# A graph-attention layer on one core: one set of inverse roots per graph for two normalisations, and an addition moved from VectorE to GpSimd

**Profile.** One profiled execution on the slowest core, in us unless ns is written; L12 is line 12 of the kernel. 1 busy time (PEld: TensorE's weight loads), 2 busy tenths in 40 slices (PEclk: granted clock), 3 DMA queues, 4 the chain that ended last, 5 costly groups with the idle time before them and its releaser, 6 DMA issues.

```text
span 504.5 us, 15749 instructions
## 1 busy us (share of the span) xinstructions
PE 409.5 (81%) x6586; PEld 400.3 (79%) x6586; DVE 443.8 (88%) x701; ACT 442.4 (88%) x539; POOL 393.2 (78%) x234
## 2 busy tenths in 40 slices
PE   6928989699968998589867999679967999798730
PEld 6728989699958988588866999579967999698730
DVE  4386889998899989999799997999799998997895
ACT  2499699999999998999989999999989999999402
POOL 3189999999997698578987599669997699989601
PEclk9878989979987899799999799879998799899965
DMA  7581769337702753157512873147412062110021
GB/s 135 99 329 14 76 253 157 96 31 137 299 23 68 84 251 128 55 71 149 214 64 86 84 256 126 43 68 123 199 79 84 4 250 89 44 43 1 3 84 42
DMA packets 14899, 56.00 MB, mean 111 GB/s; under 512 B 1648, under 2 KB 2544, under 8 KB 10736
## 3 DMA queue, kind: packets, MB, share of 16 engines
q1 hardware_dynamic: 12656, 46.62, 24.5%
q0 software_dynamic: 2176, 8.39, 16.9%
HBM read 75.71 MB, written 4.46 MB: 159 GB/s over the span
## 4 chain that ended last, share of the span: by engine, by line
DVE 37%; ACT 20%; issue 18%; PE 13%; POOL 9%; DMA 1%; DVEq 1%; ACTq 0%; POOLq 0%
ACT g L616 16%; DVE g L746 10%; POOL g L392 7%; DVE sumg L750 6%; PE acc L517 5%; PE mps L538 4%; DVE xp L855 3%; ACT xn L650 3%; POOL rs L376 2%; PE fps L482 2%; DVE stats L899 2%; DVE agg L892 2%; DVE fps L922 2%; DVE stats L775 2%; DVE num L874 1%
## 5 line engine op out<-in xcount | busy, mean ns | idle before, releaser
L392 POOL TENSOR_SCALAR g<-s1bc,bigs 128x1024 uint8<-128x1024 f32 x164 | 331.3, 2020 | 45.3 <-PE acc L517 20.1
L616 ACT ACTIVATE g<-s1bc,bigs 128x1024 fp8e4<-128x1024 f32 x340 | 358.7, 1146 | 0.0
L517 PE MATMUL acc<-xp,g 128*128 128x102 bf16 x4096 | 218.9, 216 | 29.1 <-DVE g L746 11.0
L517 PEld LDWEIGHTS acc<-xp,g 128*128 128x128 fp8e4 x4096 | 212.7, 101 | 33.1 <-issue 32.2
L746 DVE TENSOR_TENSOR g<-g,mask 128x2048 uint32<-128x2048 uint32 x64 | 151.2, 2363 | 30.2 <-POOL g L392 17.7
L538 PE MATMUL mps<-xp,mask 128*128 128x136 bf16 x1536 | 118.6, 237 | 1.0 <-ACT mask L632 1.0
L538 PEld LDWEIGHTS mps<-xp,mask 128*128 128x128 fp8e4 x1536 | 113.4, 99 | 1.1 <-issue 1.1
L376 POOL TENSOR_TENSOR rs<-var,minus_half 128x8 f32<-128x8 f32 x16 | 39.9, 2497 | 50.2 <-DVE var L912 39.2
L750 DVE TENSOR_REDUCE sumg<-acc 128x272 f32<-128x816 f32 x64 | 63.9, 998 | 0.2
L452 PE MATMUL mps<-pack,adj 128*128 128x32 bf16 x512 | 15.5, 178 | 17.2 <-ACT mask L632 13.4
L452 PEld LDWEIGHTS mps<-pack,adj 128*128 128x128 fp8e4 x512 | 14.5, 98 | 18.7 <-issue 18.7
(11 more groups left out here) (75 smaller groups left out, 302.5 us busy)
## 6 DMA issues: line engine op xcount, KB each, us to landing
s1bc<-s_rows SPq DMA_DIRECT2D x32, 1024.0 KB, 6.6
adj<-in_adj_dram POOLq DMA_DIRECT2D x8, 1024.0 KB, 13.9
x_res<-in_x_dram SPq DMA_DIRECT2D x9, 512.0 KB, 4.0
x_ln<-in_x_dram SPq DMA_DIRECT2D x7, 512.0 KB, 6.5
out_dram<-x_res SPq DMA_DIRECT2D x7, 512.0 KB, 2.8
out_dram<-x_res SPq DMA_DIRECT2D x2, 256.0 KB, 2.0
s_rows<-sT SPq DMA_DIRECT2D x8, 32.0 KB, 3.2
w_sb<-in_L_gnn_W_dram SPq DMA_DIRECT2D x1, 64.0 KB, 3.8
```

The costliest lines, as they stand in the source:

```text
L392: pool.tensor_scalar(gu8[:, h % NG, j, :], s1bc[:, h, :], BIG, bigs2[p][:, j, h:h + 1], ALU.mult, ALU.add).then_inc(gen_pool, 1)
L517: last = nc.tensor.matmul(acc[h % 2][:, t, 0:CP].rearrange("p (a c) -> p a c", a=PARTS), g8[:, h % NG, j, t * P:(t + 1) * P], xp16[p][:, j ...
L616: nc.scalar.activation(g8[:, h % NG, j, :], s1, ACT.Relu, bias=bigs2[p][:, j, h:h + 1], scale=BIG, saturate=False).then_inc(gen_act, 1)
```

**Starting point.**

| | before |
|---|---|
| median of 3 runs | 506.64 us |
| profiled execution, its own time | 506.28 us |
| span in the profile | 504.5 us |
| TensorE matmul busy | 409.5 us (81%) |
| VectorE busy | 443.8 us (88%) |
| ScalarE busy | 442.4 us (88%) |
| GpSimd busy | 393.2 us (78%) |
| GpSimd, inverse roots (L376, 16 times) | 39.9 us, 2497 ns each; 50.2 us idle ahead of them, 39.2 of it ended by the variance of the output (L912) |

**Task.**

```python
h = jnp.maximum(_layernorm(x, axis=-1), 0.0)
...
Wh = (x @ W).reshape(Bx, Nx, H, HEAD_DIM)
s1 = jnp.einsum('bnhd,d->bnh', Wh, a1)
s2 = jnp.einsum('bnhd,d->bnh', Wh, a2)
e = s1[:, :, None, :] + s2[:, None, :, :] + edge_emb[edge_types]
e = jnp.where(e > 0, e, 0.2 * e)
e = jnp.where((adj == 0)[..., None], jnp.float32(-1000000000.0), e)
alpha = jax.nn.softmax(e, axis=2)
h = jnp.einsum('bijh,bjhd->bihd', alpha, Wh).reshape(Bx, Nx, OUT_F)
mu = jnp.mean(h, axis=-1, keepdims=True)
var = jnp.mean(jnp.square(h - mu), axis=-1, keepdims=True)
hn = (h - mu) * jax.lax.rsqrt(var + LN_EPS) * ln_gamma + ln_beta
return jax.nn.elu(hn)
...
x = x + _L0_gnn_ref(h, adj, adj, ...)
```

**Patch.** The two sets of roots that GpSimd took per graph (the output of b-1 in slot 2, the input of b+2 in slot 3) become one operation on twice as many elements, in slot 4. VectorE takes the statistics of the output in slot 2 rather than 1 and those of the input in slot 3 rather than 2, and writes both variances with one instruction. The addition of the two branches, 128 x 1088 elements in f32, leaves VectorE (slot 0) for GpSimd (start of slot 2). The last two graphs have no input ahead and keep roots of their own.

```diff
+        def out_shift(n):
+
+            if isinstance(n, int) and n >= Bn - 3:
+                return p_shift, n - (Bn - 3) + 1
+            return ln_shift, n + 4
...
-            def inverse_roots(n, half, roots, negated, done):
-                pool.tensor_tensor(rs[:, half, :], var[:, half, :], minus_half[:, :], ALU.pow).then_inc(roots, 1)
+            def inverse_roots(n, halves, roots, negated, done):
+                pool.tensor_tensor(rs[:, halves, :], var[:, halves, :], minus_half[:, halves, :], ALU.pow).then_inc(roots, 1)
...
+            def add_up(n, p):
+
+                pool.wait_ge(p_rho, n + 1)
+                pool.wait_ge(p_sub, n + 1)
+                pool.tensor_tensor(num[:, :, :].rearrange("p (t h) c -> p t (h c)", t=T),
+                                   num[:, :, :].rearrange("p (t h) c -> p t (h c)", t=T), summ[p][:, :, :],
+                                   ALU.add).then_inc(p_add, 1)
+
             def batch(b, p, front, post, ahead):
                 for h in range(H):
+                    if h == 2 and post:
+                        add_up(b - 1, 1 - p)
                     if h < H - 2:
                         gen(b, p, h + 2)
...
-                    if h == 2 and post:
-                        pool.wait_ge(p_var, b)
-                        inverse_roots(b - 1, 1, p_roots, p_neg, p_shift)
-                    if h == 3 and ahead:
+                    if h == 3 and not ahead:
+                        pool.wait_ge(p_var, b - (Bn - 3))
+                        inverse_roots(b - (Bn - 2), slice(1, 2), p_roots, p_neg, p_shift)
+                    if h == 4 and ahead:
                         pool.wait_ge(ln_var, b + 3)
-                        inverse_roots(b + 2, 0, ln_roots, ln_neg, ln_shift)
+                        inverse_roots(b + 2, slice(0, 2 if post else 1), ln_roots, ln_neg, ln_shift)
...
-                v.tensor_scalar(var[:, half, :], mv[:, half, :, 1], EPS, None, ALU.add).then_inc(ln_var, 1)
+                halves = slice(0, 2) if both else slice(half, half + 1)
+                if both:
+                    dve.wait_ge(p_mv, (n - 2) * T)
+                v.tensor_scalar(var[:, halves, :], mv[:, halves, :, 1], EPS, None, ALU.add).then_inc(ln_var, 1)
...
                     if h == 0 and post:
                         combine(b - 1, 1 - p)
-                        add_up(b - 1, 1 - p)
-                    if h == 1 and post:
-                        normalise(b - 1)
-                        out_stats(b - 1)
                     if h == 2:
                         if front:
                             keep_scores(b + 1, 1 - p)
-                        if ahead:
-                            ln_in(b + 2)
+                        if post:
+                            normalise(b - 1)
+                            out_stats(b - 1, alone=not ahead)
...
                     if h == 3 and front:
                         row_max(b + 1)
+                        if ahead:
+                            ln_in(b + 2, both=post)
```

More of the change, by code:

```diff
@@ L108, in gat_block @@
         ident = sb("ident", [P, P], F32)
-        minus_half = sb("minus_half", [P, T], F32)
+        minus_half = sb("minus_half", [P, 2, T], F32)
         w_sb = sb("w_sb", [P, F], F32)
@@ L359, in _ @@
             pool.memset(ident[:, :], 0.0).then_inc(ident_zero, 1)
-            pool.memset(minus_half[:, :], -0.5).then_inc(consts, 1)
+            pool.memset(minus_half[:, :, :], -0.5).then_inc(consts, 1)
             pool.wait_ge(ident_zero, 1)
@@ L373, in load_adj @@
                 pool.dma_start(tiles(adj8[:, :, :]), nodes(graph(adj, n))).then_inc(adj_ld, 16)
-            def inverse_roots(n, half, roots, negated, done):
-                pool.tensor_tensor(rs[:, half, :], var[:, half, :], minus_half[:, :], ALU.pow).then_inc(roots, 1)
+            def inverse_roots(n, halves, roots, negated, done):
+                pool.tensor_tensor(rs[:, halves, :], var[:, halves, :], minus_half[:, halves, :], ALU.pow).then_inc(roots, 1)
                 pool.wait_ge(roots, n + 1)
-                pool.tensor_scalar(nrs[:, half, :], rs[:, half, :], -1.0, None, ALU.mult).then_inc(negated, 1)
+                pool.tensor_scalar(nrs[:, halves, :], rs[:, halves, :], -1.0, None, ALU.mult).then_inc(negated, 1)
                 pool.wait_ge(negated, n + 1)
-                pool.tensor_tensor(shift[:, half, :], mv[:, half, :, 0], nrs[:, half, :], ALU.mult).then_inc(done, 1)
+                pool.tensor_tensor(shift[:, halves, :], mv[:, halves, :, 0], nrs[:, halves, :], ALU.mult).then_inc(done, 1)
             def gen(b, p, h):
@@ L399, in _ @@
                 pool.wait_ge(ln_var, n + 1)
-                inverse_roots(n, n, ln_roots, ln_neg, ln_shift)
+                inverse_roots(n, slice(n, n + 1), ln_roots, ln_neg, ln_shift)
             gen(0, 0, 0)
             gen(0, 0, 1)
+            def add_up(n, p):
[4 more added lines that the diff above has]
+                                   ALU.add).then_inc(p_add, 1)
             def batch(b, p, front, post, ahead):
                 for h in range(H):
+                    if h == 2 and post:
+                        add_up(b - 1, 1 - p)
                     if h < H - 2:
@@ L415, in batch @@
                         load_adj(b + 2)
-                    if h == 2 and post:
-                        pool.wait_ge(p_var, b)
-                        inverse_roots(b - 1, 1, p_roots, p_neg, p_shift)
-                    if h == 3 and ahead:
+                    if h == 3 and not ahead:
+                        pool.wait_ge(p_var, b - (Bn - 3))
+                        inverse_roots(b - (Bn - 2), slice(1, 2), p_roots, p_neg, p_shift)
+                    if h == 4 and ahead:
                         pool.wait_ge(ln_var, b + 3)
-                        inverse_roots(b + 2, 0, ln_roots, ln_neg, ln_shift)
+                        inverse_roots(b + 2, slice(0, 2 if post else 1), ln_roots, ln_neg, ln_shift)
             for b in range(Bn):
                 batch(b, b % 2, b < Bn - 1, b > 0, b < Bn - 2)
-            pool.wait_ge(p_var, Bn)
-            inverse_roots(Bn - 1, 1, p_roots, p_neg, p_shift)
+            pool.wait_ge(p_var, 3)
+            inverse_roots(2, slice(1, 2), p_roots, p_neg, p_shift)
         @block.tensor
@@ L654, in unit_out @@
             def unit_out(n, dst, t0=0, t1=T, front=False):
-                act.wait_ge(p_shift, n + 1)
+                act.wait_ge(*out_shift(n))
                 settle(act)
@@ L766, in keep_mterm, with ln_in @@
                                            mterm_bank(q)[:, c, :], ALU.mult, ALU.add).then_inc(summ_done, 1)
-            def ln_in(n, source=x_ln, half=0):
+            def ln_in(n, source=x_ln, half=0, both=False):
                 if half:
@@ L798, in unit_out @@
             def unit_out(n, t0, t1):
-                dve.wait_ge(p_shift, n + 1)
+                dve.wait_ge(*out_shift(n))
                 for t in range(t0, t1):
@@ L894, in normalise, with out_stats @@
                                 ALU.mult).then_inc(p_agg, 1)
-            def out_stats(n, pieces=1, between=None):
+            def out_stats(n, pieces=1, alone=True):
                 dve.wait_ge(p_agg, n + pieces)
@@ L899, in out_stats @@
                     v.bn_stats(stats2[:, t, :], agg[:, t, :]).then_inc(p_stats, 1)
-                if between:
-                    between()
                 dve.wait_ge(p_stats, (n + 1) * T)
@@ L906, in out_stats @@
                 if not is_zero(n):
-                    dve.wait_ge(p_shift, n)
+                    dve.wait_ge(*out_shift(n - 1))
                     settle(dve)
@@ L910, in out_stats @@
                     v.bn_aggr(mv[:, 1, t, :], stats2[:, t, :]).then_inc(p_mv, 1)
-                dve.wait_ge(p_mv, (n + 1) * T)
-                v.tensor_scalar(var[:, 1, :], mv[:, 1, :, 1], EPS, None, ALU.add).then_inc(p_var, 1)
+                if alone:
+                    dve.wait_ge(p_mv, (n + 1) * T)
+                    v.tensor_scalar(var[:, 1, :], mv[:, 1, :, 1], EPS, None, ALU.add).then_inc(p_var, 1)
             def affine(n, z, t=slice(0, T), k=0):
```

**After the run.** Change in run time: +4.5%.

The kernel after the change took 528.67 us (median of 4 runs, 526.36 to 533.75) against 507.53 us of the kernel before (4 runs): 1.045 times as long, 95% interval 1.040 to 1.050. It is slower by some 21 us. The profiled execution of after is the longest of the four, 533.75 us with a span of 532.0 us, so its trace shows some 5 us more than the median.

A forecast was written before the change was run, and what follows sets the result against it. The prediction took ScalarE to set the pace, with VectorE's saving reaching the end only through ScalarE's idle time. It took 5 of 8 us, written as 506.6 - 5 = 501.5 us, range 494 to 509 us.

The forecast's parts named there:

- ScalarE sets the pace: Middle of the run: ScalarE is busy for 56.43 of 58.00 us, VectorE for 54.18 and GpSimd for 46.16.
- VectorE's saved addition of 1.94 us: Per graph, off VectorE; gains only through ScalarE's idle time, 8 to 9 us at most over some six graphs, 5 taken.
- GpSimd's tiles slip by some 6 us: Head 4's tiles on GpSimd wait for VectorE's products; roots no longer between tiles give most back before ScalarE needs shifts.
- Addition on GpSimd, 2 to 4 us: The moved addition of the branches, estimated at 2 to 4 us on GpSimd, plus a wait for VectorE's two products.
- The way to the other side: GpSimd's slipped tiles or doubled slot 4 roots come late: about 1 us wait per graph, 512 us; slower by over 1%: 0.15.
- the last sum of the forecast: The forecast time, written as 506.6 - 5 = 501.5 us, taking 5 of the 8 us.

**Why the prediction was wrong.**

The prediction was 501.5 us, 1% faster, with a range of 494 to 509 us; the changed kernel took 528.67 us, against 507.53 us before.

The main cause: the change put VectorE's division and output statistics one slot later, behind a masking that waits for ScalarE, and the input's statistics behind the next one. In one graph of the middle VectorE stood 3.47 us idle at that masking, where the statistics had been, and did them afterwards; the input's variance was ready 27.4 us after ScalarE's rectified copy rather than 20.7. The results that ScalarE needs came behind that, and its idle time over five graphs of the middle rose from 8.9 to 31.3 us: for the shift of the input it waited 11.5 us (none before), for the exponents 10.0 us (2.2 before). With the statistics alone put back, and the single root set and the addition on GpSimd kept, the kernel took 509.89 us: 18.8 of the 21 us. With only the statistics moved in the kernel before (and its two root sets one slot with them) it took 518.17 us.

Point by point:

- **ScalarE sets the pace.** Right, in that the time went with its idle time. Its busy time over five graphs is 282.0 us before and 282.9 us after, and of the 23.2 us that they grew by, 22.4 us are idle time of ScalarE.
- **VectorE's saved addition of 1.94 us reaches the end through ScalarE's wait, worth 5 to 8 us.** This step failed. It took VectorE's list for shorter by an addition and otherwise as before: the statistics, which the diff puts one slot later, stand in the forecast at nothing. ScalarE's three waits per graph (for the exponents of the next graph's scores 1.91 us, for the input's shift 2.34 us, for gamma and beta on the output 1.81 us in one graph of the changed kernel; 0.24, 0 and 1.33 us in one of the kernel before) are set by when VectorE's results come (for the shift, GpSimd's roots behind them), and that is by the order of its list, not by its sum of work. VectorE's busy time over the five graphs did fall, from 270.4 to 266.2 us. The addition was worth nothing: with it back on VectorE the changed kernel took 527.29 us, and it filled time in which VectorE otherwise stood for ScalarE (16.3 us of that wait over five graphs became 6.1). With the statistics put back it was worth nothing either: the five graphs took 291.12 us against 290.94, as VectorE waited 7.4 us in them for the sum that GpSimd now made.
- **GpSimd's tiles slip by some 6 us, and the roots out of their way give it back before ScalarE needs the shifts.** Half right. They slipped by 8.3 us in one graph of the trace, and VectorE did not suffer from them: in the whole run its masking waited 10.5 us for GpSimd, less than the 17.7 us before. But the shifts were late. The roots could not start before the input's variance, and the one set took 7.2 us from there (5.10 for the root, 1.75 for the negation, 0.22 for the shift and the gaps between), so ScalarE stood 2.34 us. Nor did GpSimd lose its waits: ahead of these roots it stood 3.85 us for the variance, and ahead of the addition 10.18 us for VectorE's products. With two sets of roots again the wait for the shift went from 11.5 to 2.1 us over five graphs, and the kernel took 521.56 us.
- **Addition on GpSimd, 2 to 4 us.** Measured at 2.48 to 4.41 us, mostly 4.41, where it starts while VectorE masks. Whatever it costs is small beside the rest: moved to GpSimd with later statistics and two root sets it makes 521.56 us of 518.17, and with later statistics and a single root set 528.67 of 527.29.
- **The way to the other side, roots of twice the size too late for ScalarE, about 1 us a graph and 512 us.** The right place, too small, and only half of the reason: the shift alone costs 2.3 us a graph, and the exponents, which were not thought of, come late as well. The size did not make the shift late by itself: with the statistics put back, a root of the same size (4.86 us) was done before ScalarE came to it.

In the last sum of the forecast 506.6 less 5 is 501.6, not 501.5; nothing hangs on it.

The parts do not add up one by one. The single root set costs about 9 us on top of later statistics (527.29 against 518.17; 7.1 with the addition on GpSimd, 528.67 against 521.56), while with early statistics the single set and the addition on GpSimd together cost 2.9 us (509.89 against 507.04), and the five graphs of the loop take the same time as before. The trace shows why: with early statistics the variance is ready ahead of GpSimd's slot 4, and ScalarE meets a finished shift. What remains shows behind the loop, where ScalarE waits 6.11 us rather than 1.16 for the last but one graph's root set.

**What to carry to other kernels.**

When two engines wait for each other in turn, an engine that is not the busiest still sets the time by the order of its list: here an addition of 1.94 us in front of a wait cost nothing, and statistics moved from in front of that wait to behind it cost 11.2 of 507 us. Before moving an operation to a later slot, look for the wait between the two places and for who needs the results behind it, and count the idle time of the busiest engine, not the busy time of the one that is relieved. Merging two small operations into one makes the earlier of their results wait for the later, and both for the larger operation; here that cost 7 to 9 us where the statistics came late, and nothing in the loop where ScalarE met a finished shift.

**What the runs showed of the hardware.**

The same small GpSimd operation takes very different times. In the kernel before, the root on 128 x 8 values took 1.67 to 3.69 us (median 1.68), and the negation 0.24 to 2.32 us. The seven long roots (2.92 to 3.69 us) began 0.14 to 0.90 us into a masking of VectorE; of the nine short ones (1.67 or 1.68 us) three ran beside no masking, and six began within 0.01 us of one, which then took 2.34 us rather than some 2.28. In one graph of the changed kernel the negation runs from 316.19 to 317.94, and VectorE's masking from 315.53 to 317.74; the root of twice the size runs from 311.01 to 316.11, and a masking from 311.01 to 313.30. The root itself takes no more than 2.94 of these 5.10 us: with only the output's statistics put back, it took 2.94 us in two graphs of five, the negation behind it 0.26 us rather than 1.75, and the masking 2.36 us. There as in the changed kernel root and masking began within 0.01 us of each other, so what decides between 2.94 and 5.10 us is not shown. The other way round, VectorE's division by row took 1.86 us while GpSimd made tiles, and 1.22 us in one graph of the kernel before, where it made none.

The Trainium skill, "SBUF — State Buffer", section "Who interferes with whom", says that a VectorE instruction with two inputs in SBUF and a GpSimd instruction that reads SBUF contend, and that the later one waits for the other to end. The trace agrees for the negation, which ends 0.2 us behind the masking.
